# Attention scores with two heads crossed over two PSUM banks for half of the batches

### What does this kernel compute?

```python
qkv = h @ W
qkv = qkv.reshape(Bn, Nn, 3, H, HEAD_DIM).transpose(2, 0, 3, 1, 4)
q, k, v = (qkv[0], qkv[1], qkv[2])
mask = jnp.where(adj == 0, -jnp.inf, 0.0)
scores = jnp.einsum('bhid,bhjd->bhij', q, k) / np.sqrt(HEAD_DIM) + mask
attn = jax.nn.softmax(scores, axis=-1)
out = jnp.einsum('bhij,bhjd->bhid', attn, v)
...
x = _layernorm(x + _L1_gnn_ref(x, L1_gnn_W, adj), axis=-1)
```

### Which lines change?

For groups 1 to 14, heads 0 and 1 exchange their banks for batches 2 and 3: bank 4 then holds head 0 of batches 0 and 1 and head 1 of batches 2 and 3, and bank 5 the rest. The maximum of head 0 becomes two operations of 128x256, one per bank, and head 0's exponentials wait for each half separately. The maximum of head 1 is still one operation, over the second half of bank 4 and the first half of bank 5; it gains a wait for the exponentials of head 0, and its four columns are in another order. TensorE gains a wait, ahead of batch 2's scores, for its own matmul of head 1 in batch 1. Groups 0 and 15 stay as they were.

```diff
@@ -254,6 +254,7 @@
 
         half_z, half_bn, half_mv, half_var, half_rstd, scalar_res = (
             sem(s) for s in ("half_z", "half_bn", "half_mv", "half_var", "half_rstd", "scalar_res"))
+        max0_done, half_scores = sem("max0_done"), sem("half_scores")
         half_made, var1_done, var2_done = sem("half_made"), sem("var1_done"), sem("var2_done")
         shift2_done, last_done, last_stored = sem("shift2_done"), sem("last_done"), sem("last_stored")
         scalar_stored = sem("scalar_stored")
@@ -318,6 +319,20 @@
 
 
         TOKEN_BANK, VALUE_BANK, PT_BANK, S_BANK = 0, 1, (2, 3), (4, 5, 6, 7)
+
+
+        def crossed(g):
+
+
+            return 0 < g < LAST
+
+        def s_bank(g, h, b):
+            return S_BANK[1 - h] if crossed(g) and h < 2 and b >= GB // 2 else S_BANK[h]
+
+        def max_column(g, h, b):
+
+            return (b + GB // 2) % GB if crossed(g) and h == 1 else b
+
 
         HGT_BANK = {0: TOKEN_BANK, 1: PT_BANK[0], 2: PT_BANK[1]}
         X1T_BANK = {0: TOKEN_BANK, 1: PT_BANK[0]}
@@ -828,10 +843,15 @@
                 pe.wait_ge(k_done, g + 1)
                 pe.wait_ge(q_done, g + 1)
                 for b in range(GB):
+                    if crossed(g) and b == GB // 2:
+
+                        pe.wait_ge(half_scores, g)
 
                     for h in range(HEADS):
-                        mm = pe.matmul(bank[:, S_BANK[h], batch(b)], queries[q][head(h), batch(b)], keys[q][head(h), batch(b)],
+                        mm = pe.matmul(bank[:, s_bank(g, h, b), batch(b)], queries[q][head(h), batch(b)], keys[q][head(h), batch(b)],
                                        start=False, stop=b == GB - 1)
+                        if crossed(g) and b == GB // 2 - 1 and h == 1:
+                            mm.then_inc(half_scores, 1)
                 mm.then_inc(s_mm, 1)
 
             def turn_probs(g, h):
@@ -1098,13 +1118,19 @@
             def exponentials(g, q, h):
                 if not exists(g):
                     return
-                act.wait_ge(max_done, g * HEADS + h + 1)
                 reach(act, pT_mm, (g - 1) * HEADS + h + 1)
                 if h == 0:
                     reach(act, rden_done, g - 1)
+                if h == 0 and crossed(g):
+                    act.wait_ge(max0_done, g)
+                else:
+                    act.wait_ge(max_done, g * HEADS + h + 1)
                 for b in range(GB):
-                    e = act.activation(probs[h][:, b, :], bank[:, S_BANK[h], batch(b)], ACT.Exp,
-                                       bias=neg_max[:, h, b:b + 1], accum_out=den[q][:, b * HEADS + h:b * HEADS + h + 1])
+                    if h == 0 and crossed(g) and b == GB // 2:
+                        act.wait_ge(max_done, g * HEADS + 1)
+                    at = max_column(g, h, b)
+                    e = act.activation(probs[h][:, b, :], bank[:, s_bank(g, h, b), batch(b)], ACT.Exp,
+                                       bias=neg_max[:, h, at:at + 1], accum_out=den[q][:, b * HEADS + h:b * HEADS + h + 1])
                 e.then_inc(exp_done, 1)
 
             def scalar_norm2(g, q):
@@ -1321,8 +1347,19 @@
                 if not exists(g):
                     return
                 dve.wait_ge(s_mm, g + 1)
-                dve.tensor_reduce(neg_max[:, h, :], bank[:, S_BANK[h], :].rearrange("i (b j) -> i b j", b=GB),
-                                  AX_X, ALU.max, negate=True).then_inc(max_done, 1)
+                scores = bank[:, S_BANK[h], :].rearrange("i (b j) -> i b j", b=GB)
+                if crossed(g) and h == 0:
+                    for i, half in enumerate(HALVES):
+                        dve.tensor_reduce(neg_max[:, 0, half],
+                                          bank[:, S_BANK[i], columns_of(half)].rearrange("i (b j) -> i b j", j=P),
+                                          AX_X, ALU.max, negate=True).then_inc((max0_done, max_done)[i], 1)
+                    return
+                if crossed(g) and h == 1:
+
+                    dve.wait_ge(exp_done, g * HEADS + 1)
+                    two = bank[:, S_BANK[0]:S_BANK[1] + 1, :].rearrange("i s c -> i (s c)")
+                    scores = two[:, GB // 2 * P:(GB // 2 + GB) * P].rearrange("i (b j) -> i b j", b=GB)
+                dve.tensor_reduce(neg_max[:, h, :], scores, AX_X, ALU.max, negate=True).then_inc(max_done, 1)
 
             def partial_stats(source, stats, bn_done):
                 for b in range(GB):
```

### Where does the old version spend its time?

The page is one execution under the profiler, slowest core; times in us unless marked ns, Lnnn a source line. Parts: engine busy times, 40 slices in busy tenths (PEclk is TensorE's granted clock), DMA queues, the critical chain, the costliest instruction groups (busy, mean ns, idle before and its releaser), DMA issues.

```text
span 470.5 us, 9898 instructions
## 1 busy us (share of the span) xinstructions
PE 450.2 (96%) x3477; PEld 369.4 (78%) x3477; DVE 363.9 (77%) x771; ACT 363.3 (77%) x976; POOL 229.7 (49%) x258
## 2 busy tenths in 40 slices
PE   8999999999999999999999999997999999999972
PEld 7899899867777899999888878775777777777751
DVE  1787778887777777777665567757899999999776
ACT  3688888886676766666666756668999999999995
POOL 1033333455454534433332213332379999999855
PEclk9999999999999999999999999999999999999998
DMA  6322111100000000000000001000103113111003
GB/s 182 110 89 64 46 50 40 45 1 0 1 2 0 0 2 0 1 0 2 0 1 0 0 13 34 24 22 5 43 4 89 49 46 92 48 47 46 24 26 89
DMA packets 30508, 15.73 MB, mean 33 GB/s; under 512 B 1120, under 2 KB 30464, under 8 KB 30464
## 3 DMA queue, kind: packets, MB, share of 16 engines
q1 hardware_dynamic: 29584, 14.75, 11.1%
q10 hardware_dynamic: 880, 0.41, 0.3%
HBM read 10.96 MB, written 4.19 MB: 32 GB/s over the span
## 4 chain that ended last, share of the span: by engine, by line
PE 72%; ACT 14%; DVE 8%; issue 5%; POOL 0%; ACTq 0%; POOLq 0%; DVEq 0%
PE bank L620 17%; PE bank L621 17%; PE bank L622 17%; ACT probs L1106 10%; PE bank L833 4%; PE bank L654 3%; PE bank L631 3%; PE bank L641 3%; DVE neg_max L1324 2%; PE bank L762 2%; PE bank L847 1%; PE bank L822 1%; PE bank L891 1%; PE bank L773 1%; DVE x_rest L1370 1%
## 5 line engine op out<-in xcount | busy, mean ns | idle before, releaser
L1050 ACT ACTIVATE gate<-bank,gate_bias 128x512 f32<-128x512 f32 (+1 forms) x182 | 112.6, 665 | 22.2 <-PE bank L622 21.2
L1106 ACT ACTIVATE probs<-bank,neg_max 128x128 f32<-128x128 f32 x240 | 84.5, 404 | 4.9 <-DVE neg_max L1324 4.9
L512 POOL TENSOR_TENSOR cell<-gate,cell 128x512 f32<-128x512 f32 (+1 forms) x32 | 43.1, 1347 | 80.3 <-ACT gate L1050 80.1
L620 PE MATMUL bank<-state_hi,wih_lo 128*128 128x512 f32 (+1 forms) x182 | 71.6, 393 | 1.5 <-ACT gate L1005 0.9
L622 PE MATMUL bank<-state_hi,wih_hi 128*128 128x512 f32 (+1 forms) x182 | 70.9, 390 | 0.0
L621 PE MATMUL bank<-state_lo,wih_hi 128*128 128x512 f32 (+1 forms) x182 | 70.9, 390 | 0.0
L1059 ACT ACTIVATE cell_tanh<-cell 128x512 f32<-128x512 f32 (+1 forms) x50 | 30.6, 613 | 49.7 <-DVE cell L1302 45.0
L1106 ACT ACTIVATION_READ_ACCUMULATOR probs<-bank,neg_max 128x1 f32 x240 | 58.5, 244 | 0.0
L620 PE MATMUL bank<-hid_hi,whh_lo 128*128 128x512 f32 (+1 forms) x128 | 49.7, 389 | 0.0
L621 PE MATMUL bank<-hid_lo,whh_hi 128*128 128x512 f32 (+1 forms) x128 | 49.0, 383 | 0.0
L622 PE MATMUL bank<-hid_hi,whh_hi 128*128 128x512 f32 (+1 forms) x128 | 48.9, 382 | 0.0
(11 more groups left out here) (146 smaller groups left out, 1071.1 us busy)
## 6 DMA issues: line engine op xcount, KB each, us to landing
xr<-in_x SPq DMA_DIRECT2D x32, 256.0 KB, 2.9
out_dram<-res SPq DMA_DIRECT2D x14, 256.0 KB, 2.8
w_raw<-in_L_gnn_Wih SPq DMA_DIRECT2D x4, 256.0 KB, 4.0
w_raw<-in_L_gnn_Whh SPq DMA_DIRECT2D x3, 256.0 KB, 3.2
out_dram<-res_last SPq DMA_DIRECT2D x2, 128.0 KB, 2.5
out_dram<-xr ACTq DMA_DIRECT2D x1, 256.0 KB, 3.0
wqkv<-in_L_gnn_W SPq DMA_DIRECT2D x1, 192.0 KB, 4.2
wg<-in_L_gnn_Wg ACTq DMA_DIRECT2D x2, 64.0 KB, 2.6
```

Source lines behind the costliest of these rows:

```text
L512: pool.tensor_tensor(c, columns(gate[j.turn][GATE_F], j.p), c, ALU.mult).then_inc(kept_done, 1)
L620: pe.matmul(out_bank, lo, x_hi, start=first, stop=False)
L1050: act.activation(columns(gate[j.turn][k], p), columns(bank[:, j.banks + k, :], p), GATE_FUNCTION[k], bias=gate_bias[:, 4 * (p - 1) + k:4 * ...
L1106: e = act.activation(probs[h][:, b, :], bank[:, S_BANK[h], batch(b)], ACT.Exp, bias=neg_max[:, h, b:b + 1], accum_out=den[q][:, b * HEADS ...
```

### What were the times without the change?

| | |
|---|---|
| median of 3 runs | 472.36 us (471.91 to 472.67) |
| profiled execution, its own time | 472.41 us |
| span of the profiled execution | 470.5 us |
| PE busy | 450.2 us (96%) |
| PE weight load busy | 369.4 us (78%) |
| DVE busy | 363.9 us (77%) |
| ACT busy | 363.3 us (77%) |
| POOL busy | 229.7 us (49%) |
| granted TensorE clock | 0.995 |
| maxima, L1324 | 64 instructions, 43.1 us |
| exponentials, L1106 | 240 instructions, 84.5 us, and 240 accumulator reads |

### What did the forecast say?

The prediction saw three orders of work ending nearly together in each attention group, with TensorE's scores upstream. A 0.2 us wait less 0.03 us regained gave 14 x 0.17 = 2.4 us more, 474.7 us, range 472.2 to 476.6 us.

### Did it help?

Run time went up by 0.85%.

The changed kernel takes 476.39 us (median; 476.16 to 476.79), the kernel before 472.51 us (471.91 to 473.03) on the same chip. The ratio is 1.0085 with a 95% interval of 1.0072 to 1.0097: 3.9 us slower.

A forecast was written before the change was run, and what follows sets the result against it.

The forecast's parts named there:

- TensorE's wait sets the outcome: In the middle of a group's scores on TensorE: the added wait sits upstream of both the scaling and the copy.
- The price of that wait: TensorE's scores, ahead of batch 2: 0.16 us exposed by waiting for its own result, plus a little for the signal, 0.2 us.
- 0.03 us per group is regained by the rest: Per attention group: some 0.03 us is regained, taken off the wait's 0.2 us to give 0.17 us.
- the early exponentials could move little: ScalarE, head 0: of the 0.16 us gap, about 0.1 us can't pass the copy, which needs TensorE's last turn.
- the two-part maximum's extra 0.1 us: VectorE, head 0's maximum: the second half costs about 0.1 us more, fitting into its 0.18 us wait before the scaling.
- head 1's new wait costs nothing: VectorE, ahead of head 1's maximum: the new wait ends about when that maximum starts anyway.
- The sum: Over 14 attention groups: 14 x 0.17 = 2.4 us added, for 474.7 us; slower had a chance of 0.76.
- The other side: TensorE's wait costs next to nothing, ScalarE gains 14 x 0.16 = 2.2 us, for 470.2 us; chance of faster 0.10.

### Why was the prediction right, and where its terms were off?

The main cause, shown: TensorE waits in the middle of the scores for one of its own matmuls. Put alone into the kernel before, this wait took the time from 472.77 us to 477.42 us, 4.7 us, where the whole change cost 3.9 us (472.51 to 476.39 us). With three such waits instead of one the time was 487.37 us. Each made the scores of a group 0.34 us longer (1.17, 1.51 and 2.18 us with none, one and three).

Point by point:

- **That TensorE's wait sets the outcome, because the scores lie upstream of all orders of work that end together: right.** TensorE's turns (the matmuls that transpose the probabilities), VectorE's scaling of the outputs and ScalarE's copy of the pair of turned heads all come behind the scores. The copy started 3.72 us behind the start of the group's masks before, 4.06 us after, and 4.06 us with the wait alone.
- **The price of that wait, 0.2 us: the term that was mis-sized; it was 0.34 us.** The prediction took the exposed end of the matmul before the wait, 0.27 - 0.11 = 0.16 us, and a little for the signal. That part came to 0.23 us: in the trace of the change the last four matmuls ahead of the wait, one per head, start at 362.67 and the four behind it at 363.01, 0.34 us later, where without a wait it would be 0.11 us. What the prediction left out is that no weight load goes ahead of the wait either. In the kernel before, the weight loads of the scores run without a gap; in the changed kernel the weight load stands idle for 0.24 us and starts again at 363.01, together with the matmuls. The four matmuls behind it last 0.37 us instead of 0.27, another 0.10 us, and the four after those start that much later. From 363.01 on the second half runs as long as the first. 0.23 + 0.10 us is, within rounding, the 0.34 us by which the scores grew. The Trainium skill, in "TensorE: Matmul & The Clock Gate", section "Step-by-step: what each phase is for", says that the drain of one matmul overlaps the fill of the next when they run back to back; the three-wait kernel agrees, since each wait takes that overlap away once and costs the same 0.34 us each time.
- **That 0.03 us per group is regained by the rest: right in size by luck.** A group took 9.34 us with the wait alone and 9.31 us with the full change. The prediction thought that the early exponentials could move little, since the copy behind them needs TensorE's last turn. The turn does gate the copy in the changed kernel (turn until 365.83, copy at 365.92), but with the early start taken out of the change the time rose to 480.18 us. Against the change without it the start is worth 0.26 us per group, more than the prediction allowed it, and it is used up by two costs of the change that the prediction put at nothing: 0.14 us for the two-part maximum and 0.11 us for head 1's new wait. Two errors of like size cancel.
- **That the two-part maximum's extra 0.1 us fits into VectorE's idle time and so costs nothing: wrong.** It does fit there: VectorE still stands idle for 0.18 us ahead of the scaling. But ScalarE waits for the maximum, and the prediction didn't follow the extra time to it: with the two-part maximum alone, and exponentials that wait for both parts, the kernel took 474.46 us, 0.13 us more per group.
- **That head 1's new wait costs nothing: right only beside the early start.** In the changed kernel head 1's maximum starts at 366.04, 0.12 us behind the copy, as before. Without the early start it begins 0.22 us behind the copy, and head 1's exponentials begin 1.01 us behind it instead of 0.90, as before.
- **The sum.** 14 x 0.17 = 2.4 us was forecast, for 474.7 us; 3.9 us was measured, and 476.39 us lies just inside the upper end of the range (476.6 us). With 0.34 instead of 0.2 the same sum is 14 x (0.34 - 0.03) = 4.3 us. The traces show 4.0 us between the masks of groups 1 and 15, since the first and the last two of these groups lost only 0.2 us each; why these lost less wasn't traced.
- **The other side**, a wait that is next to free and an early start that is gained in full (470.2 us), fails on its first half: the wait costs 0.34 us. Its second half was nearer than the prediction thought, 0.26 us for a start that it priced at 0.16 us, but the change's other parts took that back.

Where the expected gain went: it was real, but bought with a two-part maximum (0.14 us), an order between ScalarE and VectorE that would cost 0.11 us, and an order inside TensorE (0.34 us) on the path that nothing else could shorten. 0.26 - 0.14 - 0.11 leaves 0.01 us against the 0.34. The group grew by 0.30 us in the middle, so some 0.03 us of it is not accounted for. The 0.14 and 0.11 us are read from traces; of the two, only the two-part maximum was also run alone.

The Trainium skill bears on why that order is there: "TensorEngine Tiling (Array Packing)", section "Gotcha 1: PSUM Pressure", says that different row tiles cannot access the same PSUM bank at the same time. In this kernel each head's scores come from 32 rows of TensorE's array of its own, and the crossed banks make two heads write one bank. No run here shows what happens without the order.

### What carries over to other kernels?

An engine's wait for its own recent result is not a formality. On TensorE, in this run of short matmuls, it took away the overlap at both ends: its price was the end of one matmul with its signal (0.23 us) plus the weight load that couldn't go ahead (0.10 us). It was paid in full because the engine is upstream of every chain here. Before a layout is changed to let one engine start earlier, list the orders that the layout needs and price each on the engine that waits, not on the one that has room. When an early start seems worthless, take it out of the finished change: it may be paying for costs that nobody has counted.

### What did the runs show of the hardware?

A wait between matmuls of 32 rows by 128 columns (270 ns each) on TensorE's own result costs 0.34 us each, with one or with three of them per group, and with no sign of a fixed part. One maximum of 128x512 took 0.68 us, but two of 128x256 0.42 us each and 0.76 us together. And the granted clock can fall on the way into a stretch. In the kernel with the wait alone it was 0.83 from 325 to 335 us, between full speed (2.4 GHz) and the lower level (1.2 GHz) on average, and that group took 1.0 us more. In the nine microseconds ahead TensorE had been busy for 6.17 us. The kernel before was busy there for 6.18 us and kept a clock of 1.00. The kernel with three waits was busy for 6.53 us and had 0.86 afterwards. So what tipped it isn't shown.
